# Fetching routing weights in pieces of 1792 bytes, from two queues

### What does this kernel compute?

```python
x = x + _L0_conv_ref(_ln_c(x), ...)          # sign(x), sign(W), 3x3, times a box mean of |x|, relu
t = _to_tokens(x)
def _moe(tokens, router_w, w1, b1, w2, b2):
    probs = softmax(tokens @ router_w.T)
    rw, re = top_k(probs, 2);  rw = rw / rw.sum(-1)
    combine = zeros((N, E)).at[arange(N)[:, None], re].set(rw)
    out = tokens
    for e in range(E):
        h = gelu(tokens @ w1[e] + b1[e])
        out = out + combine[:, e:e + 1] * (h @ w2[e] + b2[e])
    return out
t = t + _moe(_ln_t(t))
```

### What was edited?

The scratch rows get a pitch of 512 values instead of 448, so that four rows are no longer one contiguous piece: where a partition received 7168 bytes in one piece, it receives four pieces of 1792. The two fetches for the lower 64 partitions are still issued by SyncE; those for the upper 64 are issued by ScalarE, at the start of its step, after the same two waits.

```diff
+ROW_PITCH = 512
-    c_d = nc.dram_tensor("c_scratch", [2, 2 * NE, CH], F32, kind="Internal").ap()
+    c_d = nc.dram_tensor("c_scratch", [2, 2 * NE, ROW_PITCH], F32, kind="Internal").ap()
+        def fetch(eng, p, k, e2):
+            b, _ = turn_of(p, k)
+            for q in range(2):
+                rows = c_d[b][e2 * NE + q * EP:e2 * NE + (q + 1) * EP, 0:CH]
+                dst = cbc[e2 * C:(e2 + 1) * C, b, 2 * q:2 * q + 2, :, :].rearrange("p m i n -> p (m i) n")
+                eng.dma_start(dst, rows.unsqueeze(0).broadcast_to([C, EP, CH])).then_inc(c_got[b][q], 16)
 # SyncE, put_rows
-                sp.dma_start(c_d[b], stat[...]).then_inc(c_put[b], 16)
+                sp.dma_start(c_d[b][:, 0:CH], stat[...]).then_inc(c_put[b], 16)
 # SyncE, get_rows
-                rows_of = c_d[b].rearrange("(e q r) n -> e q (r n)", e=2, q=2)
-                for q in range(2):
-                    for e2 in range(2):
-                        sp.dma_start(cbc[e2 * C:(e2 + 1) * C, b, 2 * q:2 * q + 2, :, :].rearrange("p m i n -> p (m i n)"),
-                                     rows_of[e2, q:q + 1, :].broadcast_to([C, EP * CH])).then_inc(c_got[b][q], 16)
+                fetch(sp, p, k, 0)
 # ScalarE
+            def get_rows(p, k):
+                b, nth = turn_of(p, k)
+                act.wait_ge(c_put[b], 16 * nth + 16)
+                passed(act)
+                wait(act, s_done, 4 * (7 * p.n + k - 1))
+                passed(act)
+                fetch(act, p, k, 1)
             def step(tau):
                 for j in range(NCH):
                     e = tau.live()
+                    on(tau, j, GET, get_rows)
                     on(tau, j, WEIGH, gap_tanh)
                     if e:
                         gelu(tau, j, 0)
```

More of the change, by code:

```diff
@@ L500, in put_rows @@
                 passed(sp)
-                sp.dma_start(c_d[b], stat[Q_ROW * QUAD:Q_ROW * QUAD + 2 * NE, (p.r + k + COMB) % 2, :]).then_inc(c_put[b], 16)
+                sp.dma_start(c_d[b][:, 0:CH], stat[Q_ROW * QUAD:Q_ROW * QUAD + 2 * NE, (p.r + k + COMB) % 2, :]).then_inc(c_put[b], 16)
             def get_rows(p, k):
```

### Where does the old version spend its time?

The page is one execution under the profiler, slowest core; times in us unless marked ns, Lnnn a source line. Parts: engine busy times, 40 slices in busy tenths (PEclk is TensorE's granted clock), DMA queues, the critical chain, the costliest instruction groups (busy, mean ns, idle before and its releaser), DMA issues.

```text
span 1695.5 us, 41229 instructions
## 1 busy us (share of the span) xinstructions
PE 1551.5 (92%) x9461; PEld 599.0 (35%) x9461; DVE 1389.9 (82%) x4535; ACT 1037.9 (61%) x1663; POOL 671.5 (40%) x2180
## 2 busy tenths in 40 slices
PE   6999948689999999899989998999899999999877
PEld 2333313233343333333333333333333333333322
DVE  3888851789998999798979897989799989898874
ACT  4666626567675766576756665666566666555443
POOL 2444411644444444344434443434344444444300
PEclk8999956889999999999999999999999999999998
DMA  5888745489999999899989999999999999987887
GB/s 162 250 259 256 244 137 165 115 199 231 238 233 232 243 233 232 211 226 235 239 208 223 241 229 219 231 231 234 217 236 236 237 232 224 214 202 183 185 188 169
DMA packets 161164, 367.84 MB, mean 217 GB/s; under 512 B 29328, under 2 KB 132096, under 8 KB 160928
## 3 DMA queue, kind: packets, MB, share of 16 engines
q1 hardware_dynamic: 159904, 364.61, 85.7%
q10 hardware_dynamic: 1024, 0.61, 0.1%
HBM read 283.92 MB, written 54.59 MB: 200 GB/s over the span
## 4 chain that ended last, share of the span: by engine, by line
DMA 49%; SPq 16%; issue 12%; PE 10%; POOL 6%; DVE 4%; ACT 1%; POOLq 1%; DVEq 0%; ACTq 0%
DMA c_scratch<-stat 48%; SPq L513 13%; PE z L759 2%; PE bank L773 2%; POOL rtz L1346 1%; POOL rtz L1347 1%; POOL rtz L1345 1%; PE z L525 1%; POOL prt L1348 1%; PE bank L686 1%; PE z L560 1%; DMA cbc<-c_scratch 1%; DVE hs L1192 1%; PE bank L532 1%; SPq L490 1%
## 5 line engine op out<-in xcount | busy, mean ns | idle before, releaser
L1192 DVE TENSOR_TENSOR hs<-z,cbc 128x896 f32<-128x896 f32 x448 | 466.9, 1083 | 62.2 <-DMA cbc<-c_scratch 39.1
L919 ACT ACTIVATE z<-z,b1s 128x896 f32<-128x896 f32 x448 | 423.3, 978 | 149.3 <-PE z L759 148.7
L759 PE MATMUL z<-u,w1s 64*128 64x448 f32 x1792 | 417.5, 582 | 25.4 <-DVE hs L1192 25.2
L773 PE MATMUL bank<-hs,w2s 128*64 128x448 f32 x1792 | 408.7, 556 | 0.1
L759 PEld LDWEIGHTS z<-u,w1s 64*128 64x128 f32 x1792 | 155.5, 190 | 226.8 <-issue 116.1
L1384 POOL COPY cs<-cs 112x192 bf16<-112x192 bf16 x112 | 38.9, 347 | 389.2 <-DVE cs L1272 389.2
L899 ACT ACTIVATE stat<-bank 128x448 f32<-128x448 f32 x109 | 59.2, 543 | 202.5 <-PE bank L525 202.5
L773 PEld LDWEIGHTS bank<-hs,w2s 128*64 128x64 f32 x1792 | 112.4, 136 | 155.1 <-issue 128.7
L1345 POOL TENSOR_TENSOR rtz<-rt 112x8 f32<-112x8 f32 x336 | 66.8, 199 | 242.6 <-DVE rt L1173 225.1
L686 PE MATMUL bank<-xs,cw_pass 128*64 128x448 bf16 x1344 | 150.9, 360 | 0.0
L1392 POOL TENSOR_TENSOR x1t<-yr,xin 128x448 f32<-128x448 f32 x112 | 127.0, 1134 | 50.8 <-POOL rt L1348 34.7
(11 more groups left out here) (147 smaller groups left out, 2625.8 us busy)
## 6 DMA issues: line engine op xcount, KB each, us to landing
cbc<-c_scratch SPq DMA_DIRECT2D x448, 448.0 KB, 7.5
xin<-in_x_dram SPq DMA_DIRECT2D x168, 224.0 KB, 7.9
xs<-sg SPq DMA_DIRECT2D x448, 58.0 KB, 6.6
v_scratch<-x1t SPq DMA_DIRECT2D x112, 224.0 KB, 2.7
vt<-v_scratch SPq DMA_DIRECT2D x112, 224.0 KB, 8.5
out_dram<-ob SPq DMA_DIRECT2D x112, 224.0 KB, 8.6
xs<-in_x_dram SPq DMA_DIRECT2D x56, 224.0 KB, 3.3
c_scratch<-stat SPq DMA_DIRECT2D x112, 28.0 KB, 8.7
```

The source lines that it names most:

```text
L759: pe.matmul(bank[2 * (m % 2) + i][:, :CH], w1s[rows, m * 128:(m + 1) * 128], u[rows, k, :], start=True, stop=True).then_inc(z_ps, 1)
L773: mm = pe.matmul(rows[i], w2s[:, m, :], hs[:, m, i, :], start=False, stop=(m == EP - 1))
L919: nc.scalar.activation(hidden, hidden, ACT.Gelu, bias=b1s[:, m:m + 1]).then_inc(h_done, 1)
L1192: nc.vector.tensor_tensor(hs[:, m, :, :], z[:, 2 * (m % 2):2 * (m % 2) + 2, 0:CH], cbc[:, b, m, :, :], ALU.mult).then_inc(s_done, 1)
```

### What were the times without the change?

| What | Value |
|---|---|
| Time, median of 3 runs (lowest to highest) | 1696.76 us (1690.47 to 1700.68) |
| Profiled execution, its span | 1697.26 us, 1695.5 us |
| Busy: PE, DVE, ACT, POOL | 92%, 82%, 61%, 40% of the span |
| Busy from 800 to 1000 us: PE, DVE, ACT | 188.64, 173.57, 128.60 of 200 us |
| Data queue q1, whole span | 159904 packets, 364.61 MB, 85.7% of 16 engines' time |
| Data queue q1 in the first pass, 130 to 180 us | 8092 packets, 12.89 MB, 81.2% of 16 engines' time |
| Data queue q1 in the main pass, 800 to 900 us | 8738 packets, 22.18 MB, 92.0% of 16 engines' time |
| Fetches of `cbc` from `c_scratch` | 448, of 448 KB each, 7.5 us from issue to landing |
| Put of `c_scratch` from `stat` | 112, of 28 KB each, 8.7 us from issue to landing |

### Did it help?

Slower: a run takes 1.7% more time than it did.

| | Time, median (range) | Ratio to before, 95% interval |
|---|---|---|
| Before | 1694.82 us (1690.47 to 1700.68) | |
| After | 1724.28 us (1720.19 to 1729.09) | 1.0173 (1.0137 to 1.0208) |

A forecast was written before the change was run, and what follows sets the result against it. After the first pass transfers were taken to set the pace, through the put queued behind SyncE's fetches. 1697 + 45 for late tanh + 8 for put stalls - 39 for weights gave about 1711 us, range 1660 to 1775.

The forecast's parts named there:

- ScalarE's issues ahead of tanh: At each step's start, two ScalarE fetch issues delay tanh some 0.4 us in a loop with little slack: 45 us.
- The wait for the put one step earlier: ScalarE waits earlier for the routing rows' put, landing in 8 to 9 us of an 11.8 us step; stalls cost 8 us.
- The wait for the weights mostly goes: VectorE's 39.1 us idle for fetched weights, about 0.35 us in each of 112 chunks, would mostly go.
- With half the fetch off SyncE's queue the put should land earlier.: The routing rows' put lands 8.20 us after issue, behind four fetches in SyncE's queue; moving half away should shorten that.
- I expect the smaller pieces to cost no more.: Fetch packets of 1792 instead of 7168 bytes cost nothing extra, judged by first-pass rates: 19.8 against 15.1 bytes a nanosecond.
- The sum: Whole-kernel total: 1697 + 45 (late tanh) + 8 (put stalls) - 39 (weights wait), about 1711 us.
- The strongest way to the other side: TensorE and VectorE absorb the late tanh and the whole weights wait goes: 1658 us; faster by over 0.5% given 0.32.

### Why was the prediction right in its direction, and where it missed?

The main cause of the slower time is that ScalarE issues two fetches ahead of tanh, a small operation that VectorE waits for, in a loop with little slack. With nothing but those two issues moved behind the step's first two gelus the kernel took 1671.19 us instead of 1724.28: 53 us, more than the 29 us that the change lost. All the rest of the change, then, made the kernel some 25 us faster than before.

The second cause is the small pieces, which the prediction put at no cost: with everything else as in the change and the rows contiguous the kernel took 1705.60 us, 19 us less. With the fetches behind the gelus the same pieces cost nothing measurable on two queues, so this cost too hangs on what stands ahead of tanh.

**ScalarE's issues ahead of tanh (predicted: 0.4 us a step, 45 us, and 8 us for stalls on the put).** The mechanism was right and is shown by that run; the two terms together, 53 us, were too small. VectorE waited 72.9 us for tanh, 0.65 us for each of 112 chunks. Each issue took 0.63 us (median) and not the 0.46 to 0.59 us of a contiguous fetch on SyncE, and in a step read from the timeline tanh came 1.75 us after ScalarE's copy of the sums began, where the prediction put it at 1.3 us. With contiguous pieces on the same two queues the wait was 55.7 us, close to the 53: what the terms lacked came with the pieces.

**The wait for the put one step earlier (predicted: sometimes a stall, 8 us).** It is not the main cost. With the wait left ahead of tanh and only the issues behind it the time was 1671.19 us, and with both behind it 1666.03 us, two intervals that overlap. ScalarE's timeline of the changed kernel tells stalls and issues apart, in 108 of the 112 steps. From the first issue to tanh it took 152.9 us in all. In the kernel before, tanh followed 0.44 us after the copy of the sums began; beyond that, ScalarE stood 50.4 us ahead of the first issue. Of these, 21.5 us lie in four long stands, which are there too, 25.5 us in all, with waits and issues both behind the gelus, so they do not come from the moved waits. The other 28.9 us are the stalls, nearly as many as the 30.9 us, counted in the same way, with the wait alone ahead of tanh. So the stalls were longer than 8 us, but where the issues came later they cost some 5 us of the kernel's time; what they cost on top of early issues was not tried.

**The wait for the weights mostly goes (predicted: up to 39 us back).** Right: VectorE's idle time ahead of the weighing fell from 62.2 to 19.8 us, and the weights were no longer its main releaser. Two things can do this. One is the second queue: with ScalarE's waits and fetches moved behind two gelus VectorE waited 0.2 us for tanh and still only 23.5 us ahead of the weighing, with contiguous pieces, or 19.6 with small ones; with small pieces on one queue it was 103.6. The other is the late tanh itself, which makes VectorE reach the weighing later: with all fetches on one queue and ScalarE only waiting ahead of tanh it fell to 22.5 us, and the kernel still took 1742.35 us.

**"With half the fetch off SyncE's queue the put should land earlier."** It did not: the median from issue to landing was 9.1 us, and 9.4 us with contiguous pieces, against 8.7 before. So the four fetches ahead of it in SyncE's own queue are not the whole reason for its late landing. With ScalarE's half issued behind the gelus it was 7.8 us with small pieces and 8.8 with contiguous ones; why was not tried.

**"I expect the smaller pieces to cost no more."** This is the main step that failed, and the term that the sum lacked. It took the better rate of the first pass, 19.8 against 15.1 bytes a nanosecond, for a merit of its packet size; but the first pass moves other transfers, loads and stores of images, and no broadcast of weights. Small pieces fetched by SyncE alone made the kernel 2.9% slower (1744.93 us): the same bytes took 1545 instead of 1453 us of each engine's time, 17 ns for each further piece. On two queues, with ScalarE issuing early, they cost 19 us (1724.28 against 1705.60 us with contiguous pieces); VectorE waits 17 us longer for tanh. By ScalarE's timelines that goes with the stalls ahead of the first issue, 28.9 against 13.9 us, more than with the issues, 152.9 against 149.0 us from the first of them to tanh. On two queues with the fetch behind the gelus they cost nothing that can be told (1666.03 against 1672.04 us, intervals overlapping).

**The sum.** The prediction said 1711 us, from +53 on ScalarE and -39 for the weights; measured were +72 and -42, with 1724 us. A missing cost of the pieces and a small term for tanh are one gap and not two: with contiguous pieces the wait for tanh was 55.7 us and the kernel took 1705.60 us, 10 us more than before, where the sum had 14. That 1711 us came as near as it did is in part luck: the sum is a small difference of two larger terms, the range allowed either direction, and 19 of the 29 us came from a cost that the sum did not have.

**The strongest way to the other side** was that TensorE and VectorE absorb the late tanh, which would have ended at 1658 us. Their idle times leave no sign of that, since VectorE's waits add up to the whole loss; but when tanh was not late, the kernel did come near that, at 1666 us.

What one queue can carry is seen in the stretch from 400 to 600 us of the two runs with small pieces: all four fetches from SyncE, and half of them from ScalarE behind the gelus (columns: stretch, length, busy time of PE, PEld (its weight loads), DVE, ACT and POOL with instructions, granted clock, DMA share, GB/s).

```profile
400.00:600.00 200.00, 192.20 (x1264) 75.29 (x1262) 175.88 (x590) 132.13 (x201) 85.76 (x267) 0.99 0.99 226
```

```profile
400.00:600.00 200.00, 196.86 (x1315) 77.42 (x1313) 184.17 (x620) 135.89 (x210) 89.67 (x277) 1.00 1.05 244
```

One queue is full at a share of 0.99 and moves 226 GB/s; two move 244, and TensorE does more work in the stretch. From 330 to 1600 us it is 218 against 228 GB/s. The Trainium skill ("DMA: Bandwidth & Descriptors", section "Rules for kernel authors") says that spreading transfers over SyncE, ScalarE and GpSimd does not help bandwidth and only saves issue time. By that rule the split would have gained nothing beyond SyncE's issue time; the rates here, 226 and 244 GB/s with the same pieces, differ from it, and the measurement decides. The issue time that the rule calls saved was not saved here but moved to an engine on the loop, where it cost 53 us. How much of the gain comes from the higher rate, and how much from SyncE's shorter list of issues, was not tried apart.

### What carries over to other kernels?

Before a transfer is given to a compute engine's queue, look for what stands behind it in that engine's order and who waits for it: two issues of 0.6 us in each of 112 steps cost 53 us more ahead of tanh than behind two gelus. A second queue can be worth having where a single one runs full: with ScalarE's fetches out of tanh's way the kernel took 1672 us on two queues with contiguous pieces and 1698 on one, and 1666 and 1745 with small ones. A transfer rate read from another stage says nothing about the size of its packets until the size alone has been changed.

### What did the runs show of the hardware that was not expected?

- On one queue each further piece of the broadcast fetch cost 17 ns of a transfer engine's time (1792 against 7168 bytes, in rows set further apart), and the kernel 2.9%; on two queues, with the issues out of the way, the same pieces cost nothing measurable.
- Packet times of two queues overlap: the share reads 1.05 in the stretch above, so the shares of q1 and q10 cannot be added up as occupancy, and a comparison of engine time holds between runs on one queue only.
- An issue of a fetch took 0.62 us (median) on SyncE with the small pieces and 0.59 us with the contiguous ones, all four from SyncE, so four times as many pieces hardly lengthen it.
